# Row-interaction kernel: of each eight tiles, one tile's store goes out as two transfers, of 120 rows and of 8 rows

## The chip, the cores and the metric

The kernel runs on one core of a Trainium2 chip. A core has a matrix engine (PE, with its weight loads PEld), a vector engine (DVE), a scalar engine (ACT), a GpSimd engine (POOL), a sync engine (SP) that here only issues transfers, and 16 DMA engines that carry them. The metric is device time in microseconds (us); lower is better. The kernel before takes 1205.15 us, the median of three runs (1197.93 to 1205.28).

## The reference

16384 samples each have 26 feature vectors of 128 floats (`sparse`) and one dense vector of 128 floats. The output row of a sample is its 3328 sparse floats, then the 325 inner products of all pairs of its features, then its 128 dense floats: 3781 floats.

```python
emb = sparse_features.reshape(B, NUM_FEATURES, EMB_DIM)          # 16384 x 26 x 128, f32
gram = jnp.einsum('bfd,bgd->bfg', emb, emb)
interactions = gram[:, _IU, _JU]                                 # pairs f < g
return jnp.concatenate([sparse_features, interactions, dense_features], axis=1)
```

## The kernel before, in words

The batch is cut into 128 tiles of 128 samples; a tile's samples lie on the 128 partitions. `row_buf` has 8 slots (`SLOTS`), and tile t uses slot `u = t % 8`. A slot holds the first 3653 floats of the output rows (14612 bytes a row): the load writes 3328 floats (13312 bytes a row) into it, POOL writes the 325 products behind them, and the store sends the whole row out.

For each tile, PE transposes the 26 features (L139) into four PSUM banks, ACT and DVE copy them to `emb_t` (L212, L182), PE multiplies (L152, 512 small products a tile in two halves), ACT moves the result to `gram` (L221), DVE turns it in blocks (L187) and POOL writes 25 pieces into the slot (L251) and raises `packed`.

SP issues every transfer, in an order that the code writes out. After eight loads at the start it does, tile by tile: wait for `packed` of tile t, issue the store of tile t (L107), issue the copy of the tile's dense block from DRAM to DRAM (L108, 512 bytes a row), wait until the store of tile t-3 has landed (`stored`, L102), and issue the load of tile t+5 into that slot (L103; `AHEAD = 5`). So each tile is three transfers of 128 rows on one queue, in the order store, dense copy, load. A transfer raises its semaphore by 16 in all, and a wait goes through only when every part of the transfer has landed. Sixteen groups of eight tiles follow each other; the first and the last stand apart from the loop in `Fori`. At the end SP waits for every slot's stores and for all dense copies.

Of the kernel before, what the change touches and what calls it, by code (L numbers as in the profile page):

```python
# [10 lines left out]
NQUAD = P // QUAD  # L11
SLOTS = 8
AHEAD = 5
BANK = 512
CHUNKS = 8


def interactions_kernel(nc, sparse, dense, out):
# [6 lines left out]
    row_w = sparse_w + pairs  # L25
    tiles = batch // P
    groups = tiles // SLOTS
# [12 lines left out]
    ACT_CHUNKS = (0, 1, 3, 5, 7)  # L40
    DVE_CHUNKS = (2, 4, 6)
    assert max(n for _, n in chunks) * P <= BANK and PER_BANK * NL <= BANK

    sparse_t = sparse.rearrange("(t p) n -> t p n", p=P)
    out_t = out.rearrange("(t p) n -> t p n", p=P)
    dense_t = dense.rearrange("(t p) n -> t p n", p=P)

    with ExitStack() as ctx:  # L48
        def sb(name, shape):
            return ctx.enter_context(nc.sbuf_tensor(name, shape, F32))  # L50

        def ps(name, banks):
            return ctx.enter_context(nc.psum_tensor(name, [P, banks, BANK], F32))

        def sem(name):
            return ctx.enter_context(nc.semaphore(name))

        row_buf = sb("row_buf", [P, SLOTS, row_w])
# [9 lines left out]
        stored = [sem(f"stored{k}") for k in range(SLOTS)]  # L68
# [17 lines left out]
        def earlier(g, u):  # L86

            return g * (SLOTS // 2) + u // 2

        def chunk_views(c):  # L90
            f0, nf = chunks[c]
            dst = emb_t[:, :, :, f0:f0 + nf].rearrange("d q i f -> d i q f")
            src = turned_ps[c % TBANKS][:, 0, :].rearrange(
                "d (a i q) -> d i q a", a=BANK // P, i=NQUAD)[:, :, :, 0:nf]
            return dst, src

        @block.sync
        def _(sp):
            def load(g, u, first=False):
                g, u = g + u // SLOTS, u % SLOTS  # L100
                if not first:
                    sp.wait_ge(stored[u], 16 * g)  # L102
                sp.dma_start(row_buf[:, u, 0:sparse_w], sparse_t[g * SLOTS + u]).then_inc(loaded[u], 16)  # L103

            def store(g, u):
                sp.wait_ge(packed[u % 2], START + earlier(g, u) + 1)
                sp.dma_start(out_t[g * SLOTS + u][:, 0:row_w], row_buf[:, u, :]).then_inc(stored[u], 16)  # L107
                sp.dma_start(out_t[g * SLOTS + u][:, row_w:], dense_t[g * SLOTS + u]).then_inc(dense_copied, 16)  # L108

            def group(g, first=False, last=False):  # L110
                for u in range(SLOTS):
                    store(g, u)
                    if not (first and u + AHEAD < SLOTS or last and u + AHEAD >= SLOTS):
                        load(g, u + AHEAD)

            for u in range(SLOTS):
                load(0, u, first=True)
            group(0, first=True)
            with sp.Fori(1, groups - 1) as g:
                group(g)  # L120
            group(groups - 1, last=True)
            for u in range(SLOTS):
                sp.wait_ge(stored[u], 16 * groups)
            sp.wait_ge(dense_copied, 16 * tiles)

        @block.tensor
# [145 lines left out]
```

## Time and profile before

| | before |
|---|---|
| median of three runs | 1205.15 us (1197.93 to 1205.28) |
| the profiled execution's own time | 1196.88 us |
| its span in the trace | 1195.1 us |
| PE / PEld busy | 803.5 us (67%) / 756.6 us (63%) |
| ACT / POOL / DVE busy | 566.7 us (47%) / 437.1 us (37%) / 364.7 us (31%) |
| time of the packets of SP's queue, as a share of 16 DMA engines' span | 97.2% |
| chain of work that ended last | DMA 64%, PE 19%, POOL 5%, issue 4% |

The page cuts the span into 40 slices of 29.9 us. A share of busy DMA time is a mean over the 16 DMA engines: one engine alone gives 0.0625. Packets that follow each other overlap by a few nanoseconds, so that a full share can read 1.01. The trace doesn't number the DMA engines.

### The profile page before, as it was taken

How to read it: one execution, taken by the hardware profiler on the slowest of the kernel's cores; microseconds unless marked ns; L12 is line 12 of the kernel's file. 1: busy time of each engine (PE TensorE's matmuls, PEld its weight loads, DVE VectorE, ACT ScalarE, POOL GpSimd, SP SyncE). 2: the span in 40 equal slices, each digit the busy share in tenths (PEclk: the TensorE clock that was granted, in tenths of full speed). 3: DMA queues.
4: the chain of work that ended last, by engine and by line, in shares of the span. 5: the costliest groups of instructions: out<-in, count | busy, mean ns of one | idle time of the engine just before them, and what ended most of it. 6: DMA issues, size and time to landing. Idle time of an engine off the chain costs nothing.

```text
span 1195.1 us, 82380 instructions
## 1 busy us (share of the span) xinstructions
PE 803.5 (67%) x36096; PEld 756.6 (63%) x36096; DVE 364.7 (31%) x513; ACT 566.7 (47%) x897; POOL 437.1 (37%) x3206
## 2 busy tenths in 40 slices
PE   4777776766776766666676676666666766676662
PEld 3667766666666766666576666666666666666562
DVE  1233333332333323232333223333222323222331
ACT  2555545544545544454444444444444444444442
POOL 1344433433343433433334333334333333333432
PEclk8899999989999899999988988889888889888997
DMA  9799999999999999999999999999999999999974
GB/s 393 291 397 410 416 418 419 421 423 424 423 421 422 419 410 407 395 403 391 403 398 388 395 371 403 402 370 389 372 403 399 369 376 385 384 402 392 378 315 199
DMA packets 55306, 466.03 MB, mean 390 GB/s; under 512 B 6144, under 2 KB 22528, under 8 KB 22528
## 3 DMA queue, kind: packets, MB, share of 16 engines
q1 hardware_dynamic: 55296, 465.92, 97.2%
q8 instruction: 4, 0.07, 0.0%
q14 instruction: 6, 0.05, 0.0%
HBM read 226.49 MB, written 247.79 MB: 397 GB/s over the span
## 4 chain that ended last, share of the span: by engine, by line
DMA 64%; PE 19%; POOL 5%; issue 4%; ACT 3%; DVE 2%; SPq 1%; POOLq 0%; DVEq 0%
DMA row_buf<-sparse_dram 48%; DMA out_dram<-row_buf 16%; PE turned_ps L139 11%; PE gram_ps L152 8%; POOL row_buf L251 5%; ACT emb_t L212 2%; DVE gram_rows L187 2%; ACT gram L221 1%; SPq L108 1%; SPq L107 0%; SPq L103 0%; DVE emb_t L182 0%; DVEq L186 0%; POOLq L248 0%; POOLq L48 0%
## 5 line engine op out<-in xcount | busy, mean ns | idle before, releaser
L251 POOL COPY row_buf<-gram_rows 128x25 f32<-128x25 f32 (+24 forms) x3200 | 436.4, 195 | 743.0 <-DVE gram_rows L187 743.0
L139 PE MATMUL turned_ps<-ident,row_buf 128*128 128x128 f32 x3328 | 482.0, 313 | 235.3 <-DMA row_buf<-sparse_dram 222.9
L139 PEld LDWEIGHTS turned_ps<-ident,row_buf 128*128 128x128 f32 x3328 | 449.9, 164 | 248.5 <-issue 247.9
L212 ACT COPY emb_t<-turned_ps 128x384 f32<-128x384 f32 (+1 forms) x640 | 343.3, 551 | 338.6 <-PE turned_ps L139 329.4
L152 PEld LDWEIGHTS gram_ps<-emb_t 128*32 128x32 f32 x32768 | 306.7, 109 | 171.2 <-issue 170.0
L152 PE MATMUL gram_ps<-emb_t 128*32 128x25 f32 x32768 | 321.6, 193 | 137.6 <-ACT emb_t L212 124.0
L221 ACT COPY gram<-gram_ps 128x400 f32<-128x400 f32 x256 | 222.3, 868 | 271.0 <-PE gram_ps L152 267.4
L182 DVE COPY emb_t<-turned_ps 128x384 f32<-128x384 f32 (+1 forms) x384 | 235.3, 633 | 259.6 <-PE turned_ps L139 249.2
L187 DVE STREAM_TRANSPOSE gram_rows<-gram 128x800 f32<-128x800 f32 x128 | 129.4, 1011 | 552.7 <-ACT gram L221 552.7
L212 ACT ACT_TABLE_LOAD x1 | 1.3, 1283 | 0.9 <-PEq L264 0.9
L198 DVE MEMSET emb_t<- 128x768 f32 x1 | 0.7, 698 | 1.3 <-PEq L264 1.3
L243 POOL TENSOR_SCALAR_AFFINE_SELECT ident<-ident 128x128 f32<-128x128 f32 x1 | 0.3, 292 | 1.2 <-DVE emb_t L198 1.2
L241 POOL MEMSET ident<- 128x128 f32 x1 | 0.2, 204 | 0.4 <-POOLq L264 0.4
L264 POOL MEMSET const-float32-0.0<- 128x1 f32 x1 | 0.1, 98 | 0.2 <-issue 0.2
L264 POOL MEMSET const-bfloat16-1.0<- 128x1 bf16 x1 | 0.1, 101 | 0.0
L264 POOL MEMSET const-uint8-127<- 128x1 uint8 x1 | 0.1, 101 | 0.0
L264 POOL MEMSET const-float32-1.0<- 128x1 f32 x1 | 0.1, 98 | 0.0
## 6 DMA issues: line engine op xcount, KB each, us to landing
out_dram<-row_buf SPq DMA_DIRECT2D x128, 1826.5 KB, 28.2
row_buf<-sparse_dram SPq DMA_DIRECT2D x128, 1664.0 KB, 30.8
out_dram<-dense_dram SPq DMA_DIRECT2D x128, 64.0 KB
```

The source lines that it names most:

```text
L108: sp.dma_start(out_t[g * SLOTS + u][:, row_w:], dense_t[g * SLOTS + u]).then_inc(dense_copied, 16)
L139: last = nc.tensor.transpose(at, row_buf[:, u, f * D:(f + 1) * D], ident[:, :])
L152: last = nc.tensor.matmul(at, emb_t[:, q, i, :], emb_t[:, q, i, 0:NL], start=True, stop=True)
L182: nc.vector.tensor_copy(dst, src).then_inc(gathered[c % TBANKS], 1)
L187: nc.vector.transpose(gram_rows[u % 2][:, :, :], gram[u % 2][:, :, :]).then_inc(gram_read[u % 2], 1)
L198: nc.vector.memset(emb_t[:, :, :, NF:], 0.0).then_inc(zeroed, 1)
L212: nc.scalar.copy(dst, src).then_inc(gathered[c % TBANKS], 1)
L221: nc.scalar.copy(dst, src).then_inc(gram_moved, 1)
L241: nc.gpsimd.memset(ident[:], 0.0).then_inc(zeroed, 1)
L243: nc.gpsimd.affine_select(out=ident[:], in_=ident[:], compare_op=ALU.not_equal, fill=1.0, base=0, pattern=[[-1, P]], channel_multiplier=1) ...
L251: last = nc.gpsimd.tensor_copy(row_buf[:, u, at:at + NL - f], gram_rows[u % 2][:, f, f + 1:NF])
L264: nc = bacc.Bacc("TRN2", target_bir_lowering=False, num_devices=1)
```

## The change

SP's part alone changes. Slots 0 to 6 keep one store of 128 rows. For slot 7, the eighth tile of each group, the store goes out as two transfers on the same queue, one behind the other: rows 0 to 119, then rows 120 to 127. Both raise `stored[7]`, by 16 each, so its waits count in steps of 32 (`PARTS`). Bytes, the order of the tiles, the loads and the dense copies stay as they are, and so does the work of the other engines. The program has 16 transfers more (400 in place of 384).

```diff
+MOST = 120
...
+        PARTS = [1] * (SLOTS - 1) + [2]
...
-                    sp.wait_ge(stored[u], 16 * g)
+                    sp.wait_ge(stored[u], 16 * PARTS[u] * g)
...
             def store(g, u):
                 sp.wait_ge(packed[u % 2], START + earlier(g, u) + 1)
-                sp.dma_start(out_t[g * SLOTS + u][:, 0:row_w], row_buf[:, u, :]).then_inc(stored[u], 16)
+                if u < SLOTS - 1:
+                    sp.dma_start(out_t[g * SLOTS + u][:, 0:row_w], row_buf[:, u, :]).then_inc(stored[u], 16)
+                else:
+
+                    sp.dma_start(out_t[g * SLOTS + u][0:MOST, 0:row_w], row_buf[0:MOST, u, :]).then_inc(stored[u], 16)
+                    sp.dma_start(out_t[g * SLOTS + u][MOST:, 0:row_w], row_buf[MOST:, u, :]).then_inc(stored[u], 16)
                 sp.dma_start(out_t[g * SLOTS + u][:, row_w:], dense_t[g * SLOTS + u]).then_inc(dense_copied, 16)
...
-                sp.wait_ge(stored[u], 16 * groups)
+                sp.wait_ge(stored[u], 16 * PARTS[u] * groups)
```

On SP, at the end of the loop's body, the last tile of a group stood before as follows (`ISA` is the wait named behind it, or the setting of an address; 128x3653 is rows by floats):

```order
L103 ISA [waits stored3]
L103 DMA row_buf<-sparse_dram 128x3328
L107 ISA [waits packed1]
L107 DMA out_dram<-row_buf 128x3653
L108 ISA
L108 DMA out_dram<-dense_dram 128x128
L103 ISA [waits stored4]
```

In the changed kernel the same place on SP reads:

```order
L107 ISA [waits stored3]
L107 DMA row_buf<-sparse_dram 128x3328
L115 ISA [waits packed1]
L115 DMA out_dram<-row_buf 120x3653
L116 ISA
L116 DMA out_dram<-row_buf 8x3653
L117 ISA
L117 DMA out_dram<-dense_dram 128x128
L107 ISA [waits stored4]
```

One issue (L116) has come in between the store and the dense copy; nothing else has moved.

## Rows read from the trace of the kernel before

**Rows 1.** The page's 40 slices of the span: DMA busy tenths, and GB/s
```profile
DMA  9799999999999999999999999999999999999974
GB/s 393 291 397 410 416 418 419 421 423 424 423 421 422 419 410 407 395 403 391 403 398 388 395 371 403 402 370 389 372 403 399 369 376 385 384 402 392 378 315 199
```

**Rows 2.** The page's DMA queues: packets by size, MB, share of 16 engines
```profile
DMA packets 55306, 466.03 MB, mean 390 GB/s; under 512 B 6144, under 2 KB 22528, under 8 KB 22528
...
q1 hardware_dynamic: 55296, 465.92, 97.2%
```

**Rows 3.** Busy time by stretch of 100 us, with clock, DMA share and GB/s
```profile
core 0: us, PE busy (x) PEld busy (x) DVE busy (x) ACT busy (x) POOL busy (x), PEclk, DMA share, GB/s
...
200.00:300.00 100.00, 68.28 (x3109) 64.52 (x3110) 31.73 (x45) 49.02 (x79) 37.51 (x275) 0.93 1.01 423
300.00:400.00 100.00, 70.71 (x3120) 66.60 (x3119) 32.91 (x47) 49.99 (x81) 38.87 (x285) 0.93 1.01 422
400.00:500.00 100.00, 67.84 (x3108) 63.89 (x3106) 32.21 (x46) 49.31 (x79) 39.55 (x291) 0.93 1.01 407
...
700.00:800.00 100.00, 67.75 (x2846) 63.68 (x2846) 31.25 (x44) 47.17 (x76) 37.50 (x275) 0.88 0.98 384
```

**Rows 4.** The same view for short stretches of the last 40 us
```profile
1155.50:1160.50 5.00, 2.40 (x256) 2.30 (x256) 0.96 (x1) 1.98 (x3) 0.00 (x0) 1.00 0.94 383
1161.00:1164.00 3.00, 3.00 (x15) 3.00 (x16) 0.59 (x1) 1.07 (x2) 3.00 (x24) 0.50 0.06 24
1164.50:1169.50 5.00, 3.49 (x266) 3.15 (x264) 1.21 (x2) 2.71 (x5) 0.00 (x0) 1.00 0.91 376
1170.40:1174.20 3.80, 2.94 (x75) 2.71 (x76) 2.20 (x4) 2.66 (x5) 3.27 (x25) 1.00 0.08 26
...
1182.50:1187.50 5.00, 0.00 (x0) 0.00 (x0) 0.00 (x0) 0.00 (x0) 0.00 (x0) 0.50 0.94 384
1188.00:1194.00 6.00, 0.00 (x0) 0.00 (x0) 0.00 (x0) 0.00 (x0) 0.00 (x0) 0.50 0.06 26
```

**Rows 5.** Timeline of the last tiles: start, us, instruction, idle before and releaser
```profile
1160.95 4.64 PE L139 MATMUL turned_ps<-ident,row_buf 128*128 128x128 f32 x26 [2.31 <-DMA row_buf<-sparse_dram]
...
1169.84 3.05 PE L139 MATMUL turned_ps<-ident,row_buf 128*128 128x128 f32 x26 [0.99 <-DMA row_buf<-sparse_dram]
...
1181.92 0.34 SPq L107 DMA_DIRECT2D out_dram<-row_buf  x1
```

**Rows 6.** The page's DMA issues: count, KB each, median us to landing
```profile
out_dram<-row_buf SPq DMA_DIRECT2D x128, 1826.5 KB, 28.2
row_buf<-sparse_dram SPq DMA_DIRECT2D x128, 1664.0 KB, 30.8
```

**Rows 7.** Chain of waits, 500 to 600 us: start, us, what
```profile
493.45 30.81 DMA row_buf<-sparse_dram
...
536.83 28.50 DMA out_dram<-row_buf
...
565.49 31.81 DMA row_buf<-sparse_dram
```

**Rows 8.** Waits of the whole run, first SP's: total us, times, longest
```profile
SPq L107 <- POOL row_buf L251: 710.5, 128, 21.2
SPq L103 <- DMA out_dram<-row_buf: 20.3, 37, 1.9
...
PE turned_ps L139 <- DMA row_buf<-sparse_dram: 222.9, 110, 7.5
```

**Rows 9.** SP's timeline at one tile: start, us, issue
```profile
508.72 0.35 SPq L107 DMA_DIRECT2D out_dram<-row_buf  x1
509.33 0.55 SPq L108 DMA_DIRECT2D out_dram<-dense_dram  x1
```

**Rows 10.** PE's wait for loads in two stretches, 200 to 400 and 700 to 1100 us
```profile
PE turned_ps L139 <- DMA row_buf<-sparse_dram: 40.0, 23, 2.9
...
PE turned_ps L139 <- DMA row_buf<-sparse_dram: 83.8, 39, 4.2
```

## The prediction, made before the changed kernel was run

> **What bounds the kernel now.** I read the page's slices first. The DMA engines are busy nine tenths or more of nearly every slice [rows 1], and no compute engine is above 67%. PE waits 222.9 us for loads, in 110 of 128 tiles [rows 8]: 1.7 us a tile, so the compute chain is fed by the transfers, not the reverse. But the transfers don't run at one rate. From slice 5 to 14 they move 416 to 424 GB/s, later 369 to 403 [rows 1]; by hundreds of microseconds 423 and 422, then 407, then 384 at a share of 0.98 [rows 3]. So something slows them after about 420 us.
>
> Next I read the end, where little is left to hide behind. In the six microseconds from 1188 us the DMA share is 0.06 at 26 GB/s, and one engine of sixteen gives 0.0625: a single engine works alone there [rows 4]. It is no accident of the last store. Between 1161 and 1164 us and between 1170.4 and 1174.2 us the share is 0.06 and 0.08 as well, while in the stretches between all engines run (0.91 to 0.95) [rows 4]. Fifteen engines have done all that was issued and stand still, and one still works off a backlog. Everybody waits for it: PE's last transposes but one start at 1160.95 us, after 2.31 us without their load [rows 5], and the fifteen then get nothing until the next store is issued.
>
> How large is the backlog? A load needs 30.8 us from issue to landing [rows 6], and 30.81 and 31.81 us on the chain [rows 7]. At 423 GB/s its 1.70 MB would need 4.0 us. A transfer counts as landed when its last engine is done, so this is the late engine's queue: some 27 us of work stand ahead of a new load. An engine with such a queue never runs dry. The late engine is therefore busy from the first load to the end of the span, and **its own work sets the time**. The chain goes round through it: load 30.81, compute, store 28.50, next load in the freed slot [rows 7].
>
> The falling rate fits this. At first the late engine falls behind while the others run at full rate. When the lead has used up the slots and the queue, the others can go no faster than it does, and 423 falls to 384 GB/s. That is my reading; the other one, that memory itself is slower later on, is a rival below.
>
> **Which work each engine has.** SP's queue carried 55296 packets and 465.92 MB [rows 2]. 128 tiles x 3 transfers x 128 rows are 49152 row packets, and the 6144 packets left are just those under 512 B: 16 small ones for each of the 384 transfers. So each 128-row transfer is closed by 16 engines, which is 8 rows each. One engine's share is 29.12 MB; the late one takes it at 29.12 / 1.19 = 24.5 GB/s, while 423 GB/s are 26.4 for each. It is 7 to 8% slower, not broken.
>
> **The change, part by part.** Bytes don't change. The price of a store row (14612 bytes) on the late engine is 0.56 us at the 26 GB/s that it shows alone [rows 4], 0.60 at its mean of 24.5. For 16 tiles, the change deals 120 + 8 rows in place of 128. The trace of before shows no 120-row transfer, so its shares are bounded. From below: rows stay 8 to an engine, 120 = 15 x 8, and the late engine is the one left out. It loses 16 x 8 rows, 72 to 77 us. From above: 120 rows go in equal shares to fewer engines, say 8 x 15, the late one among them: 7 rows more, 16 x 7 x 0.56 = 63 us longer. In between: the late engine keeps 8 rows and gets none or one of the other eight, 0 to 9 us. I take the first, because 8 to an engine is what the packets of all 384 transfers show [rows 2], and because sixteen cannot share 120 rows evenly; which engine is left out, the trace doesn't tell.
>
> The Trainium skill (DMA: Bandwidth & Descriptors, section on why a DMA increments its semaphore by 16) says that a transfer takes the largest count up to 16 that divides its rows, on the lowest-numbered engines: 15 for 120 rows and 8 for 8 rows, so the last engine would get nothing of either. The same page (Latency and other measured facts) says that engines 7 and 15 are usually slower than the rest, though it suspects a cause in transfers issued by GpSimd, which this kernel doesn't have. With engine 15 late the sum would be the one below; with engine 7 late it would be 9 us longer than before. No row here numbers the late engine.
>
> SP's own cost: one issue more in eight tiles, 0.35 us, or 0.62 us until the next one can follow (508.72 to 509.33) [rows 9]. SP spends 710.5 us waiting for `packed` [rows 8], 5.5 us a tile, which hides it. Without that cover it would cost 16 x 0.62 = 10 us. The dense copy and the load behind it come 0.6 us later, into queues that are full: nothing. `stored[7]` now needs both transfers; the load behind that wait joins a long queue too, and the waits at L103 are 20.3 us in all [rows 8].
>
> **The sum.** The late engine: 1195.1 - 72 = 1123 us, or 1118 at the higher price. Now the fifteen others may bind. All bytes at 423 GB/s: 465.92 / 423 = 1101.5 us. Start: slices 1 to 3 moved 393, 291 and 397 GB/s [rows 1], short by 188/423 of a slice, 13.3 us. The engines that take one row more each: 16 x 0.553 (14612 bytes at 26.4 GB/s) = 8.8 us. End: from the start of the last transposes (1169.84, when their load has landed) to the issue of the last store (1181.92) there are 12.1 us [rows 5]; it then needs some 5.5 us; an engine has up to four stores of 4.4 us to fill those 18 us, so 0 to 9 us idle, I take 4. Together 1128 us, just above the late engine's 1123. Span 1128; with the 1.8 us around the span the execution's time is 1130. The profiled execution (1196.88) lay 0.7% below the median of 1205.15, so on the median's scale 1138 us. Compute doesn't take over: with 23 waits in 200 us, one a tile, a tile takes 8.7 us, of which 1.74 are waiting, so 7 us are work [rows 10], under the 8.6 us a tile that the transfers will need (3.64 MB at 423 GB/s), at a granted clock of 0.93 as at 0.88 [rows 3].
>
> **The rivals.**
> *Relieved, but the rest holds less than 423.* If memory is slower after 420 us whatever the late engine does, the mean is between 423 and about 400 (407 at 400 to 500 us): at 412 GB/s 1131 + 26 = 1157 us, 1167 on the median's scale, up to 1190. For it: the loss of rate also shows as fuller packets (a share of 0.98 at 384 GB/s [rows 3]; engines that merely wait should show less). Against: the share would also look full if transfers trickle to engines that hold nothing else.
> *The late engine is not the one left out.* Then it keeps its rows or gets 16 more: 1205 to 1214, no change. For it: nothing in the trace orders the engines. The Trainium skill's rules for kernel authors (same page) lean this way: two transfers over disjoint partitions share the same engines, so splitting isn't worth the bother. By that rule the time would stay at 1205; it assumes that both pieces spray over all sixteen, which 120 rows may not.
> *Slower: 120 rows go to fewer engines, the late one among them.* 1195 + 63 = 1258 us, 1269 on the median's scale. It decides as soon as the late engine gets 1.3 rows more per split tile (12 us in all). Against it: 8 rows to an engine is all that the packets show so far.
>
> **Chances and range.** Forecast (1115 to 1150): 0.60. Relieved but less (1150 to 1190): 0.20. Late engine not relieved (1200 to 1215): 0.12. Slower (above 1217): 0.08. The first two together are 0.80, so the range is 1115 to 1192. A change of 1% is about what a measurement of this kernel can tell from none. Faster by over 1%: 0.79; within 1%: 0.12; slower: 0.09.
>
> **What the changed profile would show.** If right: slices after the fifteenth stay above 415 GB/s; the last stretch with a share of 0.06 shrinks from 7 us to under 2, and the 0.06 valleys between the last stores go or become 0.00; PE's wait for a load falls from 2.1 us each late in the run (83.8 in 39 [rows 10]) below 1.5. With 15 and 8 engines the small packets become 6144 + 16 x 7 = 6256; a split over 8 and 8 leaves 6144. If the late engine wasn't left out, the valleys stay at 0.06 and the rate at 384. If the rate falls after 420 us without any 0.06 stretch at the end, the second case holds.

## The result, and the profile after

| | before | after |
|---|---|---|
| median (lowest to highest) | 1203.62 us (1197.93 to 1205.28) | 1267.57 us (1259.23 to 1276.68) |
| profiled execution: own time, span | 1196.88, 1195.1 us | 1270.58, 1268.8 us |

The changed kernel is slower by 5.6% (ratio 1.0557, interval 1.0508 to 1.0606), some 64 us. The forecast was 1138 us, with a range that ended at 1192, so both the size and the sign were wrong. Slow executions (over 1.5% above the fastest of the same kernel) are left out of times and ratios; only the last experiment had any, two of its four.

The page of the changed kernel, with the lines that answer to [rows 1, 2, 6]: the 40 slices, the packets, the chain by engine, and the DMA issues (count, KB each, median us to landing):

```profile
DMA  9799999999999999999999999999999999999975
GB/s 392 294 406 391 423 393 422 407 407 357 381 398 325 394 371 361 392 374 372 363 376 367 333 389 350 372 397 341 372 338 389 389 338 383 340 367 391 360 303 174
DMA packets 55418, 466.04 MB, mean 367 GB/s; under 512 B 6256, under 2 KB 22640, under 8 KB 22640
...
q1 hardware_dynamic: 55408, 465.92, 95.9%
...
DMA 67%; PE 15%; POOL 5%; issue 4%; SPq 3%; ACT 3%; DVE 2%; POOLq 0%; DVEq 0%
...
row_buf<-sparse_dram SPq DMA_DIRECT2D x128, 1664.0 KB, 32.6
out_dram<-row_buf SPq DMA_DIRECT2D x112, 1826.5 KB, 30.9
```

Three things stand here. The small packets are 6256 = 6144 + 16 x 7: each split store is closed by 15 + 8 engines, as the prediction had it. The rate doesn't stay above 415 GB/s after slice 15; from the tenth slice on it is below [rows 1] in most. And it falls in a rhythm: 357, 325, 361, 363, 333, 350, 341, 338, 338 and 340 are two to four slices apart. A slice is 31.7 us and a group of eight tiles takes 79 us, so this is about one dip for each split store.

Stretches of the changed kernel, first those of [rows 3], then one in which a split store is carried, then the last four us (columns as in [rows 3]):

```profile
200.00:300.00 100.00, 68.39 (x3054) 64.46 (x3054) 30.38 (x44) 46.78 (x75) 37.73 (x275) 0.88 1.00 409
700.00:800.00 100.00, 61.23 (x2740) 57.88 (x2728) 28.14 (x40) 43.67 (x69) 34.29 (x250) 0.91 0.97 358
387.50:394.00 6.50, 3.11 (x28) 2.82 (x26) 2.84 (x4) 3.49 (x6) 3.43 (x25) 1.00 0.92 252
1264.00:1268.00 4.00, 0.00 (x0) 0.00 (x0) 0.00 (x0) 0.00 (x0) 0.00 (x0) 0.50 0.06 23
```

In the third row the engines are as busy as in a stretch of [rows 4] (0.92 against 0.94), but move 252 GB/s in place of 383: the same engines, each with a packet in hand, get less through. Single packets show it too: the median row of a store takes 0.55 us in both kernels, but 1015 of the 16384 rows take over 0.9 us, and 328 did before. The last row is the late engine alone again (0.06). It was not relieved.

The waits of the changed kernel (total us, times, longest), which answer to [rows 8]:

```profile
PE turned_ps L148 <- DMA row_buf<-sparse_dram: 279.4, 107, 7.5
...
SPq L112 <- POOL row_buf L260: 488.6, 105, 21.4
SPq L115 <- POOL row_buf L260: 86.6, 16, 8.8
SPq L107 <- DMA out_dram<-row_buf: 41.5, 42, 3.0
```

PE waits 2.6 us for a late load (2.0 before). SP still waits 575 us for POOL, so its extra issue is covered, as forecast. Its timeline at a split store (start, us, issue) puts the two pieces 0.55 us apart:

```profile
1016.81 0.36 SPq L115 DMA_DIRECT2D out_dram<-row_buf  x1
1017.36 0.30 SPq L116 DMA_DIRECT2D out_dram<-row_buf  x1
1017.92 0.76 SPq L117 DMA_DIRECT2D out_dram<-dense_dram  x1
```

**The late engine's own clock.** The trace holds the landing time of each engine's part of each transfer. The last part to land is the late engine's (some 22 us behind the middle one from 300 us on in the changed kernel, from about 550 us on in the one before), so the distance from one last landing to the next is the time that the late engine gives to a transfer and the dense copy beside it. I worked these out for the stores of slots 4 to 7 (S4 to S7), and for the mean load, in us, over groups 6 to 13; a cycle is all of a group's eight tiles:

```
                  S4     S5     S6     S7    load   cycle
before           4.79   4.71   4.76   4.89   4.50   74.5
after            4.80   6.66   4.76   6.68   4.65   79.2
only_120         4.75   6.31   4.69   4.96   4.69   77.3
piece_7_1        4.70   7.06   4.67   6.48   4.59   78.7
halves_of_rows   4.81   4.74   4.74   5.03   4.72   76.2
sixteen_spread   5.11   7.44   4.98   6.07   4.24   77.0
sixteen_near_b   4.72   5.34   5.14   4.83   4.25   73.2
```

Here the 74 us between the two spans are found: a cycle is 4.7 us longer, and 16 of them are 75 us. Three terms make it up: +1.95 at S5, +1.8 at S7, and 8 x 0.15 = +1.2 at the loads (the other stores give 0.2 back). Of the loads' rise 0.9 us falls on the one load right behind S5 (5.47 in place of 4.61). S7 is the split store itself. S5 is not: slot 5's store is untouched. But the late engine is 22 us behind, which is two tiles, and so it works on slot 5's store just when the other engines carry the split store of slot 7. The rest of the document takes these terms apart.

**What the late engine carries.** Where one engine works alone at the end, the packets in the trace are its own. In the changed kernel the last of them are eight rows of 14612 bytes (from 1262.70 us), a closing packet of 4 bytes, one row more (1267.04 to 1267.58), a closing packet, and eight dense rows of 512 bytes. So the late engine keeps eight of the 120 rows and takes one of the other eight. Alone at the end it needs 4.9 us for all of this store, and 0.54 for the single row; in groups 6 to 13 the store takes 6.7 us, and its two closings land 1.05 us apart.

### The profile page after: what moved, and what is told of

Read it like the earlier page. It is cut to its first block, busy times and chain, and to the rows that moved or that the text cites. A ratio compares the mean times of both kernels' runs of the same rounds, so it can differ in the third digit from the quotient of the medians.

```text
span 1268.8 us, 82438 instructions
## 1 busy us (share of the span) xinstructions
PE 815.9 (64%) x36096; PEld 769.9 (61%) x36096; DVE 365.2 (29%) x513; ACT 567.3 (45%) x897; POOL 439.7 (35%) x3206
## 2 busy tenths in 40 slices
DMA packets 55418, 466.04 MB, mean 367 GB/s; under 512 B 6256, under 2 KB 22640, under 8 KB 22640
## 4 chain that ended last, share of the span: by engine, by line
DMA 67%; PE 15%; POOL 5%; issue 4%; SPq 3%; ACT 3%; DVE 2%; POOLq 0%; DVEq 0%
DMA row_buf<-sparse_dram 49%; DMA out_dram<-row_buf 18%; PE turned_ps L148 9%; PE gram_ps L161 6%; POOL row_buf L260 5%; SPq L117 2%; DVE gram_rows L196 2%; ACT emb_t L221 1%; ACT gram L230 1%; SPq L107 1%; SPq L112 0%; SPq L115 0%; SPq L116 0%; DVE emb_t L191 0%; DVEq L195 0%
## 5 line engine op out<-in xcount | busy, mean ns | idle before, releaser
L148 PE MATMUL turned_ps<-ident,row_buf 128*128 128x128 f32 x3328 | 496.6, 319 | 293.6 <-DMA row_buf<-sparse_dram 279.4
L148 PEld LDWEIGHTS turned_ps<-ident,row_buf 128*128 128x128 f32 x3328 | 464.8, 168 | 307.0 <-issue 306.0
```

Of the source, the lines that this page charges most:

```text
L148: last = nc.tensor.transpose(at, row_buf[:, u, f * D:(f + 1) * D], ident[:, :])
```

## The experiments

My theory once the result was in: the late engine is not the one left out (its packets show that), and it is held up while the other engines read neighbouring rows, because these lie on its own partitions. Rivals: two transfers cost by being two, the late engine is the eighth and got all 16 rows, or it stands apart from both and the extra rows alone cost the time.

**Is it the splitting, or the deal?** The first two runs keep the number of transfers, or the 120 rows alone.

```diff
+                    half = row_w // 2
+                    sp.dma_start(out_t[g * SLOTS + u][:, 0:half], row_buf[:, u, 0:half]).then_inc(stored[u], 16)
+                    sp.dma_start(out_t[g * SLOTS + u][:, half:row_w], row_buf[:, u, half:]).then_inc(stored[u], 16)
```

> The same tile of each eight is stored as two transfers, as in the changed kernel, but each has all 128 rows: the first the left 1826 floats of a row, the second the other 1827. So transfers, issues and waits are those of the changed kernel, and the rows are dealt to the engines as before. Neighbours theory (an engine of a 120-row transfer takes rows that lie side by side, two engines then read through the same way into SBUF, and a row takes 1.06 us in place of 0.55): no loss, 1200 to 1215 us. Transfers theory (a second transfer in a tile costs 4 us wherever it stands, by its issue, its end or the wait for both): 1260 to 1275 us, as the changed kernel.

Measured: 1215.22 us, ratio 1.0158 (1.009 to 1.0226). Two transfers of 128 rows for one cost 1.6% (on two executions), not 5.6%; that is at the very end of the range for no loss. S5 stays at 4.74.

```diff
-                    sp.dma_start(out_t[g * SLOTS + u][MOST:, 0:row_w], row_buf[MOST:, u, :]).then_inc(stored[u], 16)
```

> The changed kernel without its 8-row transfer: rows 120 to 127 of each eighth tile are not stored. Neighbours theory: the 120-row transfer alone is slow, 8 rows x (1.06 - 0.55) x 16 = 65 us, so 1240 to 1270 us, less than the changed kernel only by the one row that the late engine no longer has (9 us, or 18 at the slow price). Small-piece theory (the 8-row transfer is what holds everybody up): at or under the kernel before, 1190 to 1205 us.

Measured: 1241.07 us, ratio 1.0374 (1.0285 to 1.0463). Though 128 rows are stored less in all, the kernel is 3.7% slower than before. S5 keeps nearly all of its rise (6.31), S7 loses its own (4.96). So the deal of 120 rows makes the S5 term, and the piece of 8 rows the S7 term, 1.7 us. Its packets at the end are again eight rows, without the single one. The single row itself is 1.05 us of the 1.7 (0.56 by [rows 4]); the rest falls on the eight rows ahead of it, which take 5.6 us in place of 5.0.

**Is it neighbouring rows?** Both runs store slot 7 as eight transfers of 16 rows, one row for each engine; the rows of a transfer are every eighth partition, or neighbours.

```diff
+                    for r in range(8):
+                        sp.dma_start(out_t[g * SLOTS + u][16 * r:16 * r + 16, 0:row_w],
+                                     row_buf[r::8, u, :]).then_inc(stored[u], 16)
```

> As the run before, eight transfers of 16 rows to the same places in DRAM in the same order, but each takes every eighth partition of the slot (r, r + 8, ... r + 120) in place of 16 neighbours. So the rows of this one tile land in another order than the reference has; only the SBUF side differs from the run with neighbouring rows. Neighbours theory: the crowding is halved, a row takes about 1.06 us, 65 us more than before, 1255 to 1285 us. Transfers theory, or a theory by which the DRAM side is slow: the same as the run with neighbouring rows.

Measured: 1243.07 us, ratio 1.0391 (1.0324 to 1.0457).

```diff
-                                     row_buf[r::8, u, :]).then_inc(stored[u], 16)
+                                     row_buf[16 * r:16 * r + 16, u, :]).then_inc(stored[u], 16)
```

> On the base of the changed kernel, the eighth tile is stored as eight transfers of 16 neighbouring rows, one row for each engine. The run with spread rows, which differs from this one on the SBUF side alone, took 1243 us. Neighbours theory: neighbours crowd the same way out of SBUF, twice as much as spread rows do, so a row takes about 2.2 us in place of 1.06: 1.1 x 8 x 16 = 140 us more than with spread rows, 1350 to 1400 us. Transfers theory, or one by which the DRAM side is slow: the same 1243 us.

Measured: 1190.03 us, ratio 0.9914 (0.9876 to 0.9951): a miss, and the only version of the whole kernel that beat the one before. The naive form of my theory, that neighbours in one transfer are the harm, fell with it. The page and one stretch of this run show that it has dips too (312, 332, 334), but reaches 420 between them to the end, and its rate from 700 to 800 us is 414 where before it was 384:

```profile
GB/s 391 269 399 357 422 396 415 423 405 425 400 423 420 403 425 390 422 360 408 422 312 421 373 418 422 391 425 394 422 397 332 423 379 422 425 402 423 334 421 179
```

```profile
700.00:800.00 100.00, 67.98 (x3115) 64.27 (x3114) 32.37 (x47) 49.76 (x80) 38.65 (x285) 0.93 1.00 414
```

In the table the late engine still pays at S5 and S6 (+0.6 and +0.4), but its loads take 4.25 us in place of 4.50, 2.0 us less in a cycle. It is only 13 to 18 us behind there. Why its loads are faster was not settled. The spread version has the faster loads too (4.24), but pays 2.7 us at S5.

**Which engine is late?** The first run takes the eighth row of the small piece away from an eighth engine: if the late engine is the eighth, it goes back to nearly what it had.

```diff
+                    for lo, hi in ((0, 120), (120, 127), (127, 128)):
+                        sp.dma_start(out_t[g * SLOTS + u][lo:hi, 0:row_w], row_buf[lo:hi, u, :]).then_inc(stored[u], 16)
```

> The changed kernel with its 8-row transfer cut once more: rows 120 to 126 and row 127. If engines are taken from the first on, as many as divide the rows, then 7 rows go to the first seven engines and one row to the first. Theory E (the late engine is the eighth, and its additional row costs 1.7 us a split tile): it is spared the row, so the time is that of the run without the 8-row transfer, 1235 to 1250 us, though all rows are stored and one transfer more is issued. If the late engine is one of the first seven, or if the cost of the small piece lies in its issue or its end: 1265 to 1285 us.

Measured: 1263.81 us, ratio 1.0526 (1.0457 to 1.0596), not 1235 to 1250. The late engine isn't the eighth; it is among the seven that the 7 rows go to. Alone at the end it carries eight rows, one more, and eight dense rows: row 127, which by the order of dealing goes to the first engine, isn't its own, so it isn't the first either. The next run gives ten more dense rows of a tile to seven engines in the kernel before, and fewer to the rest.

```diff
+                for lo, hi in ((0, 119), (119, 128)):
+                    sp.dma_start(out_t[g * SLOTS + u][lo:hi, row_w:], dense_t[g * SLOTS + u][lo:hi, :]).then_inc(dense_copied, 16)
```

> The kernel before, with every dense copy (DRAM to DRAM, 512 bytes a row) as a transfer of 119 rows and one of 9. By the same rule 119 rows go to seven engines, 17 rows each, and 9 rows to nine engines. Theory E (the late engine is the eighth): it carries one dense row a tile in place of eight, 7 x 0.024 x 128 = 21 us less, so 1175 to 1190 us, and no SBUF rows are touched. Late engine among the first seven: 10 rows more a tile, 30 us slower, 1225 to 1235 us. Late engine behind the ninth: 24 us less. If the kernel weren't bound by the late engine: no change, 1198 us.

Measured: 1226.79 us, ratio 1.0234 (1.0208 to 1.0261). That lies in the range of a late engine among the seven, but the time alone doesn't prove it, since here SP is held up as well: of its wait for POOL 85.9 us are left, and the chain by engine is

```profile
SPq 81%; issue 8%; PE 6%; DMA 3%; ACT 1%; POOL 1%; DVE 0%; POOLq 0%; DVEq 0%
```

The packets do show it: the engine that is alone at the end carries 17 dense rows and one. And in the landing times (the last line of the table below) seven engines stand apart, six by 4 to 5 us and one by 15. Two variants with seven or eight engines were meant to do the same more sharply and did not, since the grouped rows were joined again:

```diff
+                sp.dma_start(out_t[g * SLOTS + u][0:126, row_w:].rearrange("(k r) n -> k r n", k=7),
+                             dense_t[g * SLOTS + u][0:126, :].rearrange("(k r) n -> k r n", k=7)).then_inc(dense_copied, 16)
+                sp.dma_start(out_t[g * SLOTS + u][126:, row_w:], dense_t[g * SLOTS + u][126:, :]).then_inc(dense_copied, 16)
```

> The kernel before, with every dense copy as one transfer of 7 blocks of 18 rows and one of the last two rows. 7 engines carry 18 rows each, two of them one row more. If the late engine is the eighth of the first eight, it gets no dense row: 128 x 0.19 = 24 us faster, 1170 to 1185 us, if the additional issue stays hidden. If it is one of the first seven: 10 rows more a tile, 30 us slower, about 1230 us. If the late engine plays no part in what bounds the kernel: no change, 1199 us.

Measured: 1211.85 us, ratio 1.0098 (1.0072 to 1.0124). The small packets stay at 6144, 16 for a tile's two pieces: 14 engines for 126 rows and 2 for 2 rows, so it is not the deal that was wanted. The engine that is alone at the end has 9 dense rows and none of the last two, so by the order of dealing it is not the second either. The variant with eight (`k=8`, one transfer) kept 16 engines:

> The kernel before, with every dense copy described as 8 blocks of 16 rows. If a transfer is dealt by its outermost dimension, as the 15 and 8 small packets of the changed kernel say, 8 engines carry it, 16 rows each (some 0.19 us more a tile), and 8 engines get nothing of it (0.19 us less); the small packets fall from 6144 to 5120. Late engine among those 8 (as it must be if it carried a piece of the 8-row transfer): 128 x 0.19 = 24 us slower, about 1223 us. Late engine among the others: 24 us faster, about 1175 us.

Measured: 1199.63 us, ratio 1.001 (0.9985 to 1.0036). It tells nothing of the question.

**Extra rows, at two places.** Four rows of every tile are stored a second time, into a scratch tensor: rows 28 to 31, or rows 92 to 95. Both give one row each to the same four engines, from different partitions.

```diff
+                sp.dma_start(scratch[g * SLOTS + u], row_buf[28:32, u, :]).then_inc(stored[u], 16)
```

> The kernel before, with one transfer more behind each store: rows 28 to 31 of the slot go a second time to a scratch place in DRAM (7.5 MB that the reference doesn't have). It is carried by four engines, one row of 0.55 us each, which leaves them 9.2 us a tile, still under the late engine's 9.3. Theory E with crowding: by the Trainium skill (DMA: Bandwidth & Descriptors, the descriptor swizzle) the eighth engine reads rows 28 to 31 and 60 to 63 of a 128-row store. If four other engines read there beside it, its own rows take longer: 1 to 2 us a tile, 1300 to 1450 us. Without crowding, or if it isn't the eighth engine: under 1230 us.

> As the run with rows 28 to 31 a second time, but rows 92 to 95, the same four engines and the same bytes. Theory E with crowding: these rows are read by the last engine in a normal store, which is not the late one and has 0.7 us a tile to spare; so at most 1240 us, clearly under the run with rows 28 to 31. If more bytes or one more transfer a tile is what costs: the same as that run.

Measured: 1274.99 us, ratio 1.0641 (1.0577 to 1.0704), and 1271.95 us, 1.0615 (1.0577 to 1.0653). Where four rows are read from makes no difference that can be told; since the late engine isn't the eighth, this is no test of crowding. With fewer rows (92 to 94, 92 and 93, 92 alone) I expected at most 1210 us as soon as the late engine gets none of them, and 1265 to 1280 if it does:

> The kernel before with three rows (92 to 94) stored a second time to a scratch place behind each store: one row each for three engines. With four rows it was 1272 us. If engines are taken from the first on and the late engine is the fourth: at most 1210 us. If it is one of the first three: 1265 to 1280 us. If an additional transfer costs 0.55 us a tile whoever carries it: 1270 us.

> The kernel before with two rows (92 and 93) stored a second time to a scratch place behind each store: one row each for two engines. With four rows it was 1272 us, with three 1279 us. If engines are taken from the first on and the late engine is the first or second: 1265 to 1280 us. If it is the third: at most 1210 us. If an additional transfer costs 0.55 us a tile whoever carries it: 1270 us.

> The same with one row (92), on one engine. If the late engine is the first: 1265 to 1280 us. If it is the second or third: at most 1210 us. If an additional transfer costs the same whoever carries it: 1270 us, here and with two rows.

Measured: 1278.67 us (1.0669, 1.058 to 1.0757), 1293.55 us (1.0805, 1.0727 to 1.0883) and 1311.28 us (1.0953, 1.0864 to 1.1042). A miss: fewer rows cost more, and why is open. By the time alone the late engine would be the first, as one row is enough. The landing times tell something else. For the loads from 150 to 250 us, the six parts that land last, in us behind the middle of the sixteen:

```
before                      0.6   0.7   0.9   1.1   1.7  10.0
4 rows (92 to 95)           7.9  11.2  11.6  12.0  13.2  13.6
3 rows                      1.0   6.9  10.6  11.3  12.1  12.3
2 rows                      0.4   0.6   6.2  11.2  11.7  12.1
1 row                       0.4   0.4   0.6   3.0  10.7  11.4
dense copy of 119 + 9       4.0   4.1   4.5   4.7   4.8  15.4
```

With k rows k + 1 engines are over 10 us behind: those that got a row become late *beside* the one that was late already (a further one, 3 to 8 us behind, I can't place). In the run with one row, the engine that has it lands two parts of a store some 0.55 us apart; one store has its last parts at 286.3, 287.1 and 287.7 us, so one late engine has no second part, and got no row. Later, from 600 us on, the engine with the row is 24 us behind and no other more than 3: it has become the slowest. Had the late engine been among those that got a row, it would stand far behind the rest, as it does in the last line. So it is none of the first four, and with the run before it is the fifth, sixth or seventh. ("First" rests on the order of dealing, named below; the traces don't number engines. That it is none of the third and fourth is an inference from the landing times, not an experiment on one engine. The runs with 7 + 1 rows, with 119 + 9 and with four extra rows were on one chip; that the late engine is the same one on other chips is taken for granted.)

**Is it what the others read?** The decisive pair. Slot 7 stores only one half of its rows, 64 rows in one transfer, 4 for each of 16 engines. Bytes, engines and transfers are the same in both; only the half of the partitions differs.

```diff
+                    sp.dma_start(out_t[g * SLOTS + u][0:64, 0:row_w], row_buf[0:64, u, :]).then_inc(stored[u], 16)
```

> The eighth tile of each group stores only rows 0 to 63, in one transfer (rows 64 to 127 are left out); 16 engines, 4 neighbouring rows each. The late engine saves 4 rows of 0.56 us in 16 tiles, 36 us: without any crowding 1199 - 36 = 1163 us. Crowding theory (other engines read from the late engine's partitions while it works on its own store): the late engine is one of the first three, which in a 128-row store read among rows 0 to 11 and 32 to 43; so this run pays for it, 1 to 2 us a split tile, 1180 to 1200 us. Odd-transfer theory (a transfer that isn't of 128 rows costs 2.6 us as such): 1205 us, here and in the run with rows 64 to 127.

```diff
+                    sp.dma_start(out_t[g * SLOTS + u][64:128, 0:row_w], row_buf[64:128, u, :]).then_inc(stored[u], 16)
```

> The same with rows 64 to 127 stored and rows 0 to 63 left out: same engines, same bytes, same count of transfers. Crowding theory: nobody reads the late engine's partitions, so 1160 to 1172 us, 15 us or more under the run with rows 0 to 63. Odd-transfer theory: the same 1205 us as that run.

Measured: 1196.72 us, ratio 0.9984 (0.9954 to 1.0014), for the low half, and 1165.5 us, ratio 0.972 (0.9662 to 0.9778), for the high half: 31 us apart, each in the range of the crowding theory. (The expectation still took the late engine for one of the first three; the test needs only that its rows lie in the low half.) The high half saves what the late engine's missing rows are worth (16 x 4 x 0.56 = 36 us); the low half gives all of it back. At S5 the late engine takes 4.73 us with the high half and 6.44 with the low one: 1.7 us, 16 times 27. The low half's stretches from 300 and 400 us:

```profile
300.00:400.00 100.00, 65.90 (x3102) 62.00 (x3101) 31.37 (x44) 48.46 (x78) 39.07 (x288) 0.94 0.98 388
400.00:500.00 100.00, 68.39 (x3102) 64.12 (x3101) 30.95 (x44) 47.81 (x77) 36.22 (x267) 0.92 0.97 378
```

and the high half's:

```profile
300.00:400.00 100.00, 70.56 (x3250) 66.74 (x3238) 33.06 (x47) 51.78 (x82) 38.45 (x282) 0.93 1.01 417
400.00:500.00 100.00, 65.74 (x3097) 61.85 (x3096) 30.94 (x44) 48.05 (x77) 39.65 (x293) 0.94 1.00 399
```

So what the other fifteen read at the time decides how long the late engine needs for its own, untouched store. The theory that a transfer of an odd size costs by itself is refuted, since these are two of the same size. The halves also go to different rows in DRAM; but the two runs with eight transfers write to the same places in the same order, and their S5 is 5.34 with neighbours and 7.44 with every eighth partition, so the partitions alone can do it. The Trainium skill (SBUF — State Buffer, Door 1: The DMA port swizzle) has partitions 0 to 63 on eight of SBUF's 16 ports and 64 to 127 on the other eight; the pair agrees with it, if the late engine's rows are in the low half. That the ports are the reason is argued, not shown.

**Can the late engine be spared?** If it is the fifth to seventh, a dense copy of 92 + 36 rows (four engines with 23 rows, twelve with 3) takes five dense rows a tile from it.

```diff
+                for lo, hi in ((0, 92), (92, 128)):
+                    sp.dma_start(out_t[g * SLOTS + u][lo:hi, row_w:], dense_t[g * SLOTS + u][lo:hi, :]).then_inc(dense_copied, 16)
```

> The kernel before, with every dense copy as a transfer of 92 rows and one of 36. By the rule of the largest divisor 92 rows go to the first four engines, 23 each, and 36 to the first twelve, 3 each. If the late engine is the fifth, sixth or seventh, it carries 3 dense rows a tile in place of 8: 5 x 0.024 x 128 = 15 us less, 1180 to 1190 us; the first four get 18 rows more, 0.42 us a tile, which keeps them under its pace. If it is one of the first four: 18 x 0.024 x 128 = 54 us more, 1245 to 1260 us. If additional transfers cost as such: above 1205 us.

Measured: 1312.93 us, ratio 1.0946 (1.0901 to 1.0992): far off. SP, which had 710.5 us to spare [rows 8], has become the bound. The chain of this run by engine:

```profile
SPq 83%; issue 7%; PE 5%; DMA 2%; ACT 1%; POOL 0%; DVE 0%; POOLq 0%; DVEq 0%
```

Its timeline on SP, two tiles:

```profile
698.46 0.35 SPq L107 DMA_DIRECT2D out_dram<-row_buf  x1
699.08 9.20 SPq L109 DMA_DIRECT2D out_dram<-dense_dram  x2
708.50 0.35 SPq L103 DMA_DIRECT2D row_buf<-sparse_dram  x1
709.05 0.35 SPq L107 DMA_DIRECT2D out_dram<-row_buf  x1
709.66 9.29 SPq L109 DMA_DIRECT2D out_dram<-dense_dram  x2
```

And what is left of SP's wait for POOL:

```profile
SPq L107 <- POOL row_buf L252: 79.9, 13, 22.7
```

The issue of the dense copies takes 9.2 us a tile, where it took 0.55 before [rows 9], and the next store can't be issued meanwhile. What the late engine gained can't be read from this run: from 600 us on four engines stand apart, three by 3 us and one by 12, and the one that is alone at the end carries 23 + 3 dense rows, so the last is now one of the first four. The same copy together with the eight near transfers of the faster version:

> The same dense copies, and the eighth tile of each group stored as eight transfers of 16 neighbouring rows, which alone took 1190 us. If both gains come from different causes they add: 1190 - 15 = 1175 us. If the gain of the 16-row transfers was only that the other engines lost their lead over the late one: 1180 to 1190 us, no better than one of both.

Measured: 1246.21 and 1261.17 us, also a miss, and by the same cause: the chain is SPq 83% here too, and 68 us of SP's wait for POOL are left. No version that spares the late engine without another cost was found.

## Why the prediction was wrong

**Late engine sets the time: right.** It is last to 1268 us as before. Four rows of it left out of one tile in eight save 34 us (high half). Ten dense rows more go with 28 us (119 + 9), but SP was held up there too.

**Eight rows to an engine, 15 + 8 engines: right.** 6256 small packets; 6128 with the 120 rows alone (15 in place of 16 for each of 16 stores). The Trainium skill (DMA: Bandwidth & Descriptors, why a DMA increments its semaphore by 16) states the largest count up to 16 that divides the rows, on the lowest-numbered engines; every count of small packets in these runs agrees (119 + 9 as 7 + 9, 126 + 2 as 14 + 2, 92 + 36 as 4 + 12), and so do the dense rows of the engine that ends last (17 + 1, 9, 23 + 3). The placing "first four" or "first seven" above is by that page.

**"The late engine is the one left out. It loses 16 x 8 rows, 72 to 77 us": the step that failed.** The count was known, the engine was not: I said that the trace doesn't tell which is left out, and still gave this case 0.80 with its variant. The 0.06 at the end stayed, and the packets there show that the late engine had eight of the 120 rows and one of the eight. The same page of the Trainium skill (Latency and other measured facts) says that engines 7 and 15 are usually slower than the others; here the late one is neither the last nor the eighth. So the engine left out had time to spare, and sparing it brought nothing.

**"Keeps its rows or gets 16 more, 0 to 9 us": the right rival, too small by two terms.** The late engine kept 8 rows and got one more for each split tile. The row was priced at 0.56 us; S7 rose by 1.8 us, 29 us in 16 tiles, of which the row itself is 1.05 us a tile and the rest a slowing of the eight rows ahead of it. And a term was missing altogether: what the other engines do meanwhile. S5 rises by 1.95 us (31 us in all) without any change to its own work, and the two halves, 31 us apart, show that this depends on the partitions read. The loads add 1.2 us a cycle, 19 us; most of it falls on the load right behind S5, but its cause is open. The halves by columns have such a rise too (4.72), so part of it comes with the splitting.

**"Slower: 120 rows go to fewer engines" named 1269 us, and 1267.57 was measured, but by chance.** It needs 8 x 15 rows and leaves 6144 small packets. Its chance of 0.08 was for the wrong mechanism.

**SP's issue at nothing: right** (0.30 us, with 575 us of waiting left). "The others at 423 GB/s" was not tested, since nothing relieved the late engine enough; even with the high half alone the rate falls to 392 from 700 us on. The Trainium skill's rule (DMA: Bandwidth & Descriptors, Rules for kernel authors) that two transfers over disjoint partitions aren't worth the bother came nearer, in that it promised no gain; but the time did not stay either, it rose by 5.6%.

## What to carry to other kernels

When one engine of a queue is late, ask of each edit what it does to that engine alone, and first find out which one it is: a deal that leaves an engine out is worth nothing if it is another. Count what the other engines read while the late one works, since that can cost it as much as rows of its own. Before a run's time is put down to such an engine, see in its chain whether the issuing engine has become the bound, as SP did wherever the dense copies were dealt unevenly (119 + 9, 92 + 36). Keep transfers at 128 rows until a run shows that another deal pays.

## What was not expected of the hardware

- The same 64-row transfers, from the low or the high half of the partitions, make a difference of 31 us.
- Fifteen engines with packets in hand (share 0.92) moved 252 GB/s in the split store, 383 in a plain one.
- The small piece made the split store 1.7 us longer on the late engine. The single row took 1.05 us of it in mid-run, and 0.54 where the engine was alone at the end. One row more for each tile, read as falling on an engine that had not been late, cost the kernel 9.5%.
- An issue on SP can take 9.2 us where four engines get 26 dense rows of a tile each. That it waits for room in their queues is argued from this alone.
- Eight transfers of 16 neighbouring rows in place of one of 128 made the kernel 0.9% faster. What makes one engine late in the first place, and why its loads take 4.50 us in one kernel and 4.25 in another, stays open.
